# Attention stage: square roots and exponentials alternate every two sequences, over a ring of four score tiles

### What does this kernel compute?

```python
def _l2_dist(Q):
    sq = jnp.sum(Q * Q, axis=-1)
    d2 = sq[..., :, None] + sq[..., None, :] - 2.0 * jnp.einsum('bhnd,bhmd->bhnm', Q, Q)
    d2 = jnp.maximum(d2, 0.0)
    return jnp.where(d2 > 0, jnp.sqrt(jnp.where(d2 > 0, d2, 1.0)), 0.0)
...
dist = _l2_dist(Q)                                  # 12 heads, 16 deep, 256 x 256
attn = jax.nn.softmax(-dist * scale, axis=-1)
out = jnp.einsum('bhnm,bhmd->bhnd', attn, V)
...
return out @ W_out.T + b_out
```

### What does the change do?

`GROUP` goes from 4 to 2, and the ring of score tiles from 8 to 4. So `lag` becomes 3, `out` 4 and `post` 5, and the loop has 64 + 5 steps. ScalarE's order is rewritten for pairs: at an even step i it takes the root of sequence i-1 and then the exponential of i-2, at an odd step the exponential of i-2 and then the root of i-1. So one of its two table switches per group of sequences now comes every two sequences, and so does the other. The work on each tile is the same.

```diff
-GROUP = 4
+GROUP = 2
+RING = 4
...
     NB, group = dims["NB"], dims["group"]
-    R = 2 * group
+    R = RING

     lag, out, post = R - 1, R, R + 1
...
             def bulk(i, n):

-                phase = i.slot(R)
-                first = i.back(phase % group)
-                t = first.back(group - 2 * (phase % (group // 2)) - n)
+                period, at = divmod(2 * i.c + n - group - 1, 2 * group)
+                t = At(period * group + at % group)
                 if not t.live(NB):
                     return
                 whole = dist[t.slot(R)][:]
-                if phase % group < group // 2:
+                if at < group:
                     act.wait_ge(clamped, t.times(FILLS, FILLS))
                     nc.scalar.activation(whole, whole, ACT.Sqrt, scale=-2.0).then_inc(rooted, 1)
                 else:
```

### What did one profiled run look like?

One profiled execution on the slowest core, in us unless ns is written; L12 is line 12 of the kernel. 1 busy time (PEld: TensorE's weight loads), 2 busy tenths in 40 slices (PEclk: granted clock), 3 DMA queues, 4 the chain that ended last, 5 costly groups with the idle time before them and its releaser, 6 DMA issues. The chain is left out here.

```text
span 2746.7 us, 70845 instructions
## 1 busy us (share of the span) xinstructions
PE 2475.9 (90%) x28184; PEld 1979.4 (72%) x28184; DVE 1960.5 (71%) x4430; ACT 1536.8 (56%) x2107; POOL 1384.8 (50%) x1621
## 2 busy tenths in 40 slices
PE   5988688988988867999975999999999999999997
PEld 3555356666666647888853888888888888888886
DVE  6888699999999844878855656666666666666653
ACT  5777499899899923333322444444444444444443
POOL 6777236776776770000002555555556555555553
PEclk9999699999999978999986999999999999999998
DMA  4666566766676527223224443343434333434232
GB/s 139 199 199 194 129 141 163 157 164 161 158 165 160 131 75 232 73 78 93 74 59 124 77 80 54 71 78 79 79 78 83 75 72 54 82 75 82 43 50 24
DMA packets 245226, 295.65 MB, mean 108 GB/s; under 512 B 45344, under 2 KB 217760, under 8 KB 244896
## 3 DMA queue, kind: packets, MB, share of 16 engines
q1 hardware_dynamic: 189600, 221.87, 30.3%
q0 software_dynamic: 55296, 69.25, 14.9%
HBM read 185.61 MB, written 105.38 MB: 106 GB/s over the span
## 5 line engine op out<-in xcount | busy, mean ns | idle before, releaser
L971 PE MATMUL experts_gu_ps<-experts_chunks,experts_wgu 128*128 128x256 f16 x6144 | 704.5, 273 | 2.5 <-DVE experts_h L1023 1.5
L971 PEld LDWEIGHTS experts_gu_ps<-experts_chunks,experts_wgu 128*128 128x128 f16 x6144 | 599.8, 98 | 72.9 <-DVE experts_h L1023 1.8
L1600 POOL DMA_INDIRECT out<-experts_y,experts_ids x256 | 425.3, 1661 | 436.4 <-DVE experts_y L1700 377.9
L1009 ACT ACTIVATE experts_silu<-experts_gu_ps 128x512 f32<-128x512 f32 x384 | 208.6, 595 | 629.3 <-PE experts_gu_ps L976 629.3
L1023 DVE SCALAR_TENSOR_TENSOR experts_h<-experts_gu_ps,experts_silu 128x512 f32<-128x512 f32 x384 | 251.0, 686 | 423.6 <-PE experts_gu_ps L976 336.8
L992 PE MATMUL experts_y_ps<-experts_wd,experts_h_hi 128*128 128x192 f16 x3072 | 396.3, 246 | 0.8 <-DVE experts_h_lo L1029 0.8
L813 DVE TENSOR_SCALAR att_dist<-att_d_ps 128x512 f32<-128x512 f32 x576 | 375.9, 678 | 25.9 <-PE att_d_ps L706 15.3
L992 PE MATMUL experts_y_ps<-experts_wd,experts_h_lo 128*128 128x192 f16 x1536 | 377.9, 246 | 0.0
L1587 POOL DMA_INDIRECT experts_rows<-packs,experts_ids x256 | 272.2, 1063 | 153.4 <-issue 59.2
L1029 DVE TENSOR_TENSOR experts_h_lo<-experts_h,experts_h_hi 128x512 f16<-128x512 f32 x384 | 250.6, 688 | 47.9 <-ACT experts_h_hi L1016 40.8
L992 PEld LDWEIGHTS experts_y_ps<-experts_wd,experts_h_hi 128*128 128x128 f16 x3072 | 270.5, 98 | 13.3 <-issue 10.6
(11 more groups left out here) (212 smaller groups left out, 4741.8 us busy)
## 6 DMA issues: line engine op xcount, KB each, us to landing
att_moving<-stack SPq DMA_DIRECT2D x128, 192.0 KB
att_fixed<-stack SPq DMA_DIRECT2D x256, 96.0 KB
packs<-att_xpack SPq DMA_DIRECT2D x64, 224.0 KB, 3.1
gates_pack<-packs SPq DMA_DIRECT2D x32, 448.0 KB, 5.1
values<-emb_vals SPq DMA_DIRECT2D x64, 204.0 KB
att_vals<-values SPq DMA_DIRECT2D x64, 204.0 KB
h<-emb_h SPq DMA_DIRECT2D x64, 192.0 KB
att_hb<-h SPq DMA_DIRECT2D x64, 192.0 KB, 2.6
```

The lines of the kernel that those rows point to most:

```text
L971: pe.matmul(self.gu_ps[v][:, half, j, :], w[v][j][:, s, cols], chunks[v][:, x, tokens], start=j == 0 and c == 0, stop=False, skip_group_ch ...
L1009: self.nc.scalar.activation(self.silu[:, u % 2], self.gu_ps[u % 2][:, :, 0, :], ACT.Silu, scale=1.0 / SPLIT).then_inc(self.silu_done, 1)
L1600: nc.gpsimd.indirect_dma_start(out=out_dram, in_=y[:, a, s, :], in_offset=None, compute_op=ALU.add, out_offset=bass.IndirectOffsetOnAxis(a ...
```

### How long did it take before?

| what | value |
|---|---|
| time, median of 3 (lowest to highest) | 2746.8 us (2745.64 to 2747.75) |
| the profiled execution: its own time / its span | 2748.44 / 2746.7 us |
| busy share of the span: PE, DVE, ACT, POOL | 90%, 71%, 56%, 50% |
| attention: first square root / last exponential start | 323.1 us / 974.5 us |
| attention: last residual addition (L847) starts | 1023.9 us |

### What happened to the run time?

The kernel now needs 0.69% less time.

The changed kernel takes 2727.65 us (median of 4, 2725.45 to 2730.56) against 2746.22 us (median of 4, 2741.65 to 2747.75): a ratio of 0.9931, 95% interval 0.9916 to 0.9946, so about 18.6 us less. The forecast was 2733 us.

The account below looks back on a forecast made before the run. VectorE was taken to set attention's steady pace at about 10.4 us a step. Replacing four opening and four draining steps by four full ones saves 23 us, the low clock returns about 9: 14 us less, 2733 us, range 2720 to 2750.

Parts of the forecast that it names:

- the steady step holds: Steady attention: the full step stays about 10.4 us, set by VectorE, with ScalarE rising to 10.2 us per step.
- exponentials still end before their turns want them: Steady attention, new order: an exponential still ends roughly 0.8 us before its turn wants it.
- The margin: Steady attention: ScalarE is left with some 0.2 us a step, just below the 10.4 us step.
- The exchange in the drain: End of attention: four draining steps without clamps, about 10 us each, go; full steps of 10.4 us come instead.
- The opening step: Start of attention: four steps that only clamp, nine parts at 0.68 us, 6.1 us each, go.
- The term for the clock: First turns, 338 to 356 us: at clock 0.50 to 0.59 TensorE bounds two full steps at 12 to 15 us, returning about 9.
- The way to the slower side: Steady steps: waits ScalarE can't absorb, 0.35 us in each of 60 steps, cost 21 us; near 2754 us; slower at 0.12.
- the sum of 14 us: Whole kernel: 23 us less from the loop's length, about 9 us given back at the low clock, experts untouched.

### Why the forecast came near, and which of its steps was wrong

The main cause of the 18.6 us: the values follow their distances three sequences behind instead of seven, so four steps in which VectorE does nothing but clamp are gone from attention's opening. From the first clamp to the first residual addition the kernel took 63.9 us before and 45.3 us after. All that follows is unchanged: the next 63 additions took 642.4 and 643.2 us. With a ring of six score tiles, so that the values follow five sequences behind, and roots and exponentials still in fours, the opening was 56.3 us and the ratio to the kernel before 0.9969. With the order by pairs but the old ring of eight, and ScalarE's list of roots and exponentials moved four steps later so that nothing queues, it was 63.5 us and the ratio 1.0002. The distance makes the gain. The order by pairs is what lets the ring be four: with fours, by the code, the first exponential would stand behind the root of sequence 3, which needs distances that TensorE fills only after the turn that waits for that exponential. This was not run.

- **That the steady step holds was right.** The forecast took a full step of 10.4 us set by VectorE and put the added half table load per sequence, 25 us in 400, into 35 us of ScalarE's idle time. Measured over full steps, the addition starts go from 381.5 to 938.3 us in 54 steps before and from 357.8 to 956.05 us in 58 after: 10.31 us each time. ScalarE rose from 90.6 to 97.5 busy us in 100. That exponentials still end before their turns want them came true too: from 500 to 900 us no wait of TensorE for ScalarE is listed.
- **The margin was read rightly.** The forecast left ScalarE some 0.2 us a step. Its work per sequence, two activations, a copy and a table load, is now 4.05 + 4.05 + 0.79 + 1.28 = 10.17 us, and 10.31 is the step. With one more load per sequence the step became 11.3 us, ScalarE was busy 398 of 400 us, and the kernel took 2807.8 us (one time).
- **The exchange in the drain was right.** Four draining steps of 10 us were to go and four full ones of 10.4 to come. The last nine intervals between additions took 85.5 us before and the last five 45.0 after, so the four that went took 40.5 us, 10.1 each, against 4 x 10.31 = 41.2 us of full steps. That the 63 additions take as long as ever says the same.
- **The opening step was a little too long.** It was put at nine parts of 0.68 us, 6.1 us. Such records overlap: 18 clamps stand as one stretch of 10.85 us, and with the waits for the next distances seven steps took 40.0 us, 5.7 us each. Four of them are 22.8 us, not 24.4.
- **The term for the clock was wrong, in size and in cause.** The forecast took 9 us off because two full steps, with turns and values at the low clock, would be bound by TensorE at 12 to 15 us instead of 10.4. Those figures give 3 to 9 us, and the sum took the upper end. What the opening lost is 22.8 - 18.6 = 4.2 us, and no part of the clock can be seen in it: with TensorE kept busy by added matmuls through its wait for the first exponential, the first four turns ran in 0.66 us instead of 1.12, and the first addition still came 45.6 us after the first clamp (one time). The clock also rose by itself, from 0.65 in the stretch from 320 to 340 us to 1.00 in the next, where the old trace still had 0.59; the forecast had carried the old stretches over into the new order.
- **What the opening lost instead lies in ScalarE's list of roots and exponentials.** That list sets the first output copy. The second tile is clamped 10.9 us after the first clamp starts; from there root 1, a load, exponentials 0 and 1, a load and root 2 take 18.6 us without a gap, and the copy starts behind them at 341.95 us, 29.5 us after the first clamp. At the old kernel's pace it would have come at about 24.8 us (47.6 - 22.8, an estimate). The list delays twice. The first turn stood 2.6 us for exponential 0, which is listed behind root 1, and the copy is listed behind root 2, so that it came 0.8 us after the values were done, and 2.5 us after with TensorE kept busy. With roots and exponentials singly, where exponential 0 stands ahead of root 1, the values were done 24.5 us after the first clamp against 28.7, with first turns at the low clock as well; the copy stood behind a longer list there and came at 36.2. No run kept the change and took both, root 1 and root 2, out of the way, so how much of the 4.2 us that would give back is open.
- **The way to the slower side did not come.** It was a wait that ScalarE could no longer absorb, in each of 60 steps. ScalarE now stands 8.1 us in 400 for the last clamp, and VectorE's wait for distances is 10.7 us in 400 as before. But a wait of that kind did arise in the opening, which this way to the slower side left out: with the order by pairs and the old ring of eight, where the values follow seven sequences behind, the first copy was listed behind seven roots and six exponentials, TensorE stood 15.7 us for it, and the kernel took 2765.0 us, ratio 1.006.

The clock term was 9 us for 4.2, the opening steps 24.4 for 22.8; the two errors partly offset, and the sum of 14 us stands against 18.6. So the mechanism of the gain was forecast, the shorter loop at an unchanged step; that the time came so near, with a term of the wrong cause in the sum, is partly luck.

### What carries over to other kernels?

In a software pipeline the distance between stages costs opening steps in which only the first stage works; count them from the trace, and the draining steps against the full ones that replace them, before asking what the finer grouping costs. A finer grouping is free as long as the added switches fit into the idle time of an engine that isn't the pacemaker, and lengthens the step beyond that: one table load of 1.28 us per sequence fitted in, and a second one made the step 1.0 us longer. In the opening steps the engines don't run at the steady pace (5.7 us a step here against 10.3), so write down what stands on an in-order engine's list ahead of the first small operation on which others wait.

### What did the runs show of the hardware beyond what was expected?

A switch between root and exponential cost what its load shows, 1.28 us, and hardly anything besides: in the changed kernel's opening two exponentials end at 336.69 us, the load starts at 336.71 and the root at 338.00. Where root and exponential alternate at every sequence and ScalarE sets the pace, its list adds up to 4.05 + 4.05 + 0.79 + 2 x 1.28 = 11.45 us, and the step was 11.3 us: no room is left for a further cost of the switches. The Trainium skill, page "ScalarE: Activation LUTs", section "What ACT_TABLE_LOAD costs", gives about 1283 ns for the load and about 1380 ns for a drain, 2.66 us in all for each switch. The trace agrees on the load (mean 1283 ns) and not on the sum; the measurement decides. By the page's 2.66 us, an estimate, a sequence would cost ScalarE 4.05 + 4.05 + 0.79 + 2.66 = 11.55 us and the change would have lengthened the step, which stayed at 10.31. The same page, "Rules for kernel authors", advises to do all the work of one table set before switching; here bursts of four ran with the values seven and five sequences behind (2746.2 and 2738.9 us), and the kernel with pairs, three behind, was the faster one (2727.7 us).
